# Attention: output gating moved beside the first maxima of the third tile, and the first unit's mask rows loaded in front of the second unit's inputs

## What was changed

`gate` goes from the second tile, where it stood in front of `low_keys`, to the third, where it stands in front of the selection of queries, and waits by the same rule for that tile. At the start of the stage the zeroing of `sel` and `veil` comes first on GpSimd and is no longer chained; the mask rows of unit 0 are loaded as soon as two of these four are zeroed, in front of the inputs and keys of unit 1. `identity` counts from a start value.

```diff
--- before.py
+++ after.py
@@ -80,10 +80,10 @@
         self.settle()
 
 
-def identity(nc, eng, ident, sem):
+def identity(nc, eng, ident, sem, start=0):
 
     eng.memset(ident[:, :], 0.0).then_inc(sem, 1)
-    eng.wait_ge(sem, 1)
+    eng.wait_ge(sem, start + 1)
     eng.affine_select(out=ident[:, :], in_=ident[:, :], compare_op=ALU.not_equal, fill=1.0, base=0,
                       pattern=[[-1, P]], channel_multiplier=1).then_inc(sem, 1)
 
@@ -698,7 +698,7 @@
             "mixed_ready", "tr_done", "tr_evac", "pv_done", "o_ready"))
         block = ctx.enter_context(nc.Block())
 
-        N_CONST = 6
+        N_SEL0, N_CONST = 2, 6
         N_IN, N_ROWS = 2 * 16, 4 * 16
         tile_rows = s["rows"].rearrange("b (h r) t -> (b h) r t", r=ROWS)
         unit = lambda name, w: s[name].rearrange("b (h w) t -> (b h) w t", w=w)
@@ -783,11 +783,13 @@
                 if left(u) >= 3:
                     inputs(1 - p, u + 3, False)
 
-            for p in two:
-                inputs(p, p, True)
-                keys(p, p, True)
+            inputs(0, 0, True)
+            keys(0, 0, True)
+            sp.wait_ge(const_ready, N_SEL0)
+            mask_rows(0, 0, True)
+            inputs(1, 1, True)
+            keys(1, 1, True)
             sp.wait_ge(const_ready, N_CONST)
-            mask_rows(0, 0, True)
             inputs(0, 2, False)
             every_unit(sp, step)
             for p in two:
@@ -798,14 +800,11 @@
 
         @block.gpsimd
         def _(pool):
-            identity(nc, nc.gpsimd, ident, const_ready)
-            ch = Chain(pool, const_ready, 2)
-            ch.settle()
+            for x in (sel[0], veil[0], sel[1], veil[1]):
+                nc.gpsimd.memset(x[:, :].bitcast(F32), 0.0).then_inc(const_ready, 1)
+            identity(nc, nc.gpsimd, ident, const_ready, N_CONST - 2)
             for p in two:
-                for x in (sel[p], veil[p]):
-                    ch.link(nc.gpsimd.memset(x[:, :].bitcast(F32), 0.0))
                 nc.gpsimd.memset(o[p][:, :], 0.0).then_inc(o_free[p], 16)
-                pool.wait_ge(o_free[p], 16)
 
             def beside_maxima(u, t):
 
@@ -859,13 +858,13 @@
                     beside_maxima(u, 0)
                     choose(i + p, 1 - p, u + 1, 2)
                 masked_sums(u, 0)
-                if not first:
-                    beside_first_maxima(u, 1, False)
-                    gate(i - 1, p, u - 2)
                 if left(u) >= 1:
                     beside_maxima(u, 1)
                     low_keys(i + p, 1 - p, u + 1)
                 masked_sums(u, 1)
+                if not first:
+                    beside_first_maxima(u, 2, False)
+                    gate(i - 1, p, u - 2)
                 if left(u) >= 2:
                     beside_maxima(u, 2)
                     choose(i + 1, p, u + 2, 0)
```

## What the kernel has to compute

```python
q, k, v = (hidden @ Wq), (hidden @ Wk), (hidden @ Wv)      # by heads: H=8, D=64, DV=128
...
rw = full.transpose(3, 1, 2, 0)                            # weights of the R=6 experts
mask = (rw != 0)
qe = einsum('hbtd,hde->hbte', q, Wq_exp)...  * mask        # expanded queries, keys
ke = einsum('hbtd,hde->hbte', k, Wk_exp)...  * mask
ve = v * mask
attn = softmax(einsum('rbqhd,rbkhd->rbhqk', qe, ke) / D ** 0.5)
o = einsum('rbhqk,rbkhd->rbqhd', attn, ve)
o = einsum('rbthd,rbth->bthd', o, rw)
g = hidden @ Wg
o = o * silu(g)                                            # the output gating
return o.reshape(b, t, VAL_DIM) @ Wo
```

## Where the time went without the edit

| | us |
|---|---|
| median of 3 runs | 2886.44 (2876.63 to 2888.24) |
| the profiled execution's own time | 2876.81 |
| its span | 2875.1 |
| busy: TensorE, VectorE, ScalarE, GpSimd | 2440.1, 1780.1, 1276.5, 1120.5 |

### Its profile

The page is one execution under the profiler, slowest core; times in us unless marked ns, Lnnn a source line. Parts: engine busy times, 40 slices in busy tenths (PEclk is TensorE's granted clock), DMA queues, the critical chain, the costliest instruction groups (busy, mean ns, idle before and its releaser), DMA issues. The chain is left out here.

```text
span 2875.1 us, 34327 instructions
## 1 busy us (share of the span) xinstructions
PE 2440.1 (85%) x10156; PEld 1654.3 (58%) x10156; DVE 1780.1 (62%) x2555; ACT 1276.5 (44%) x2546; POOL 1120.5 (39%) x1100
## 2 busy tenths in 40 slices
PE   7999949999999995972999997469898866699989
PEld 5778824444444443851888885335444315588767
DVE  4320239999999995651555553769989986311143
ACT  3222038888888883321555553643232113211121
POOL 0102036666666663535000001348998983111010
PEclk9999969999999997975999998689999998899979
DMA  5263343433433424836777773734444536200032
GB/s 183 78 180 119 95 105 108 111 102 104 122 105 104 123 66 132 311 140 241 229 229 230 228 233 125 233 113 164 171 156 155 178 120 183 66 22 22 8 102 66
DMA packets 269652, 399.91 MB, mean 139 GB/s; under 512 B 33392, under 2 KB 116352, under 8 KB 269536
## 3 DMA queue, kind: packets, MB, share of 16 engines
q1 hardware_dynamic: 234848, 347.64, 38.5%
q10 hardware_dynamic: 28704, 33.08, 3.4%
q0 software_dynamic: 5984, 17.73, 1.8%
HBM read 304.09 MB, written 94.31 MB: 139 GB/s over the span
## 5 line engine op out<-in xcount | busy, mean ns | idle before, releaser
L1021 ACT ACTIVATE attn_probs<-attn_ps_score,attn_nmax 128x512 f32<-128x512 f32 x512 | 343.2, 674 | 17.4 <-DVE attn_nmax L1095 17.4
L2479 PE MATMUL scan_ps_o<-scan_qs,scan_sel 128*128 128x512 f32 x512 | 266.8, 638 | 82.4 <-DVE scan_qs L2423 79.5
L2441 DVE TENSOR_TENSOR_SCAN scan_st<-scan_ps_dec,scan_kv 128x512 f32<-128x512 f32 x256 | 306.0, 1210 | 9.9 <-POOL scan_kv L2393 9.8
L929 PE MATMUL attn_ps_score<-attn_KK,attn_X 64*128 64x512 f32 x512 | 211.9, 465 | 20.3 <-ACT attn_probs L1021 19.8
L1109 DVE SCALAR_TENSOR_TENSOR attn_mixed<-attn_probs,attn_cf,attn_mixed 128x512 f32<-128x512 f32 x256 | 219.7, 858 | 9.1
L2479 PEld LDWEIGHTS scan_ps_o<-scan_qs,scan_sel 128*128 128x128 f32 x512 | 89.0, 194 | 231.4 <-DVE scan_qs L2423 151.3
L1084 DVE TENSOR_REDUCE attn_raw<-attn_ps_score 128x2 f32<-128x1024 f32 x128 | 156.3, 1221 | 55.1 <-PE attn_ps_score L929 54.5
L929 PE MATMUL attn_ps_score<-attn_KL,attn_X 64*128 64x512 f32 x512 | 171.6, 424 | 0.0
L85 POOL MEMSET head_ident<- 128x128 f32 x1 | 0.2, 204 | 439.5 <-POOLq L2827 439.5
L2393 POOL TENSOR_TENSOR scan_kv<-scan_vb,gla_gk 128x512 f32<-128x512 f32 x128 | 160.8, 1280 | 12.4 <-DMA scan_vb<-gv 5.5
L2393 POOL TENSOR_TENSOR scan_kv<-scan_vb,scan_gk 128x512 f32<-128x512 f32 x128 | 159.4, 1287 | 2.4 <-DVE scan_st L2441 2.4
(11 more groups left out here) (438 smaller groups left out, 6833.0 us busy)
## 6 DMA issues: line engine op xcount, KB each, us to landing
scan_vb<-gv SPq DMA_DIRECT2D x256, 256.0 KB
moe_raw<-in_L_ffn_gating SPq DMA_DIRECT2D x92, 512.0 KB
attn_spread<-rows SPq DMA_DIRECT2D x64, 384.0 KB
moe_raw<-in_L_ffn_linear SPq DMA_DIRECT2D x46, 512.0 KB, 5.4
rows_x<-out_zeros SPq DMA_DIRECT2D x23, 512.0 KB, 8.5
moe_xb<-rows_x SPq DMA_DIRECT2D x23, 512.0 KB, 6.2
rows_y<-moe_y ACTq DMA_DIRECT2D x23, 512.0 KB, 6.3
sg<-proj_tile SPq DMA_DIRECT2D x32, 256.0 KB, 2.0
```

Of the source, the lines that this page charges most:

```text
L929: last = nc.tensor.matmul(ps_score[n][:, j, :], weights, y[p][half, :], start=(r == 0), stop=(r == len(terms) - 1))
L1021: nc.scalar.activation(probs[b][:, at_j, :], ps_score[n][:, j, :], ACT.Exp, bias=nmax[b][:, at_j:at_j + 1], accum_out=Z[b][:, at_j:at_j + ...
L2441: V.tensor_tensor_scan(st[r][:, :], ps_dec[n % 2][:, :], kv[r][:, :], 0.0, ALU.mult, ALU.add).then_inc(st_ready, 1)
L2479: nc.tensor.matmul(ps_o[w][:, :], sel[:, P - GPH - GPH * d:2 * P - GPH - GPH * d], qs[i % RING][:, :], start=(d == 0), stop=(d == HALF - 1 ...
```

## Measured

Change in run time: -1.6%.

The changed kernel takes 2836.28 us (median of 4 runs, 2829.31 to 2841.26), the kernel before beside it 2882.37 us (2876.63 to 2888.24). The ratio is 0.9838, 95% interval 0.9806 to 0.9871: 46 us, or 1.6%, faster. 2840 us were forecast, in a range from 2826 to 2858.

The account below looks back on a forecast made before the run. The prediction took VectorE to set the pace in the attention stage's steady units, busy 614.40 of 635.00 us. From 2886 us it took 37 for the gate and 9 for the start: 2840 us, range 2826 to 2858.

Parts of the forecast that it names:

- The gate's term: Second tile of steady units: moving the gate away removes 1.25 us excess a unit, in 30 units, 37 us.
- both sides slowing down: Second tile: GpSimd and VectorE's mixing slow each other; mixing steps take 1.11 and 2.45 us, an undisturbed pair 1.54.
- The store of the gated output: Store, and the loads behind it, come about 3 us later in the unit; later units should not notice.
- No new overlap with mixing: Third tile: the gate runs beside the first maxima (1.22 us), the selection beside the second, so neither newly meets mixing.
- the strongest way to no gain: Third tile: the gate delays the selection into mixing, 1.25 us a unit back, leaving only the start's 9 us: 2877 us.
- The start: Start of attention stage: mask rows in front let TensorE start near 387, not 400.59; second unit's inputs limit gain to 9 us.

## Looking back

### Why the prediction was right, and where its steps missed

**The main cause.** GpSimd's 128x512 products and differences, which read and write SBUF, and VectorE's mixing step, which reads two operands from SBUF, do not run side by side: one waits until the other is through. Before, the gate (1.30 us) and the low keys behind it fell on the three mixing steps of the second tile; these took 1.11 + 2.45 us where undisturbed ones take 0.74 + 1.54, and VectorE, busy 614.40 of 635.00 us in the steady units, had no idle time to take it up. After, both GpSimd operations run beside VectorE's maxima, which read PSUM: the maxima stay at 1.22 us, and the second tile of a steady unit takes 5.05 us instead of 6.21. Over all units that is 34.2 us. With the low keys in their new place but the gate put right behind them, so again on the mixing, the tile took 5.92 us and the kernel 2863.37 us instead of 2836.28.

The ends of the operations show that it is waiting and not a slower rate. Where a first mixing step began under a GpSimd operation, it ended 0.55 us behind the end of GpSimd's record, in the old second tile (GpSimd to 717.24, mixing to 717.79) and in the new third (697.37, 697.92). So it was in every single mixing step of the trace before that began over 0.2 us ahead of such an end: 111 steps ended 0.545 to 0.555 us behind it, whether the two had overlapped for 0.20 or for 1.12 us. Where a pair of steps began under one, it ended 1.34 us behind it, both before (718.94, 720.28) and with the gate behind the low keys (704.41, 705.75). That is the undisturbed length, 0.74 or 1.54, counted from 0.2 us ahead of the end of the record. The other way round, the low keys that came during a mixing step took 1.74 us instead of 1.27. The Trainium skill, page "SBUF — State Buffer", section "SBUF: two separate sides", has the rule: VectorE and GpSimd share one pair of ports, held by an exclusive lock for a whole instruction, and a VectorE operation with two SBUF inputs takes it against a GpSimd operation that reads SBUF. These ends agree with it.

**The gate's term.** The prediction took 1.25 us of excess in the second tile from one unit and 30 units, 37 us. Measured over units 4 to 29 the tile lost 1.16 us, 1.21 in the even units and 1.10 in the odd ones, and over all units 34.2. The unit read was one of the longer kind. This step held in its mechanism and was 3 us too large. It spoke of both sides slowing down; the ends of the operations show that each waits for the other instead. The store of the gated output came 3.3 to 3.4 us later in its unit, as the prediction said, and the tiles of later units did not notice: the first tile stayed at 5.06 us.

**"No new overlap with mixing".** The prediction put the gate in the third tile at no cost, and this step failed in part. In every other unit the gate there starts 0.36 us behind the first maxima, in the units between 0.12. Where it starts late it still runs when VectorE comes to the small operation behind the maxima, which also reads two operands from SBUF: that takes 0.30 us instead of 0.16 and ends with the gate (695.75, 695.73). This operation releases the selection of the next queries, which so reaches further into the first mixing step. It had done so in these units before: the step took 0.93 us then and takes 1.04 now, against 0.74 undisturbed. In these units the third tile takes 5.36 us, before 5.19; in the units between it takes 5.06, before 5.05. Over units 1 to 31 the third tile costs 3.1 us more, 0.66 of them in the last unit. That is the mechanism which the prediction named as the strongest way to no gain; it is real, but it costs less than a tenth of what was feared (1.25 us a unit). Why the gate starts later in every other unit stays open.

**The start.** The prediction said that TensorE could start near 387 us, that the second unit's inputs would soon hold it, and that 9 us would be left. TensorE started at 385.05, the first maxima came 16.33 us earlier counted from the stage's first zeroing, and unit 0's first tile then took 12.34 us instead of 5.02, mainly because TensorE waited 5.97 us for the second unit's masked inputs. So the mechanism is shown. The size is known less well. From the first zeroing to unit 1's second tile the two traces with the old start took 68.6 and 65.3 us (the kernel before, and the gate moved alone), the three with the new one 59.6, 60.0 and 61.0: by the pair of traces taken, the start is worth 4.3 to 9.1 us, and the 9.1 of the changed kernel against the kernel before is the upper end. The kernel with the start alone changed measured 5 us less than before (ratio 0.9982, interval 0.9966 to 0.9998, so 1 to 10 us). The forecast of 9 lies within that, near its top.

**What the sum left out.** The trace before has four stretches at the lower of TensorE's two clocks (1.2 GHz instead of 2.4 GHz) in the fourth tile, which cost about 1.1 us each, 4.4 together; the changed kernel's has none there. They appeared in two traces with the gate in its old place (the kernel before, and the start changed alone) and in none of the three with the gate elsewhere, although in one of these (the gate behind the low keys) it still falls on the mixing. One trace of each does not settle whether the old place brings them on. In the two traces they make up for most of what the gate gave less than forecast: 34.2 - 3.1 + 9.1 + 4.4 - 0.1 = 44.5 us in the attention stage, where 37 + 9 = 46 were forecast and 46 lie between the medians. The gate by itself gave 31 us of the 37 in these traces, so that the total came so near is in part luck. Whether the median executions had such stretches too is not known, as a trace was kept of one execution of each kernel.

**Put together.** The gate moved alone took 38.6 us off, the start alone 5 us; together 44 of the measured 46. On top of the moved gate the start took 8.8 us off (2845.05 against 2836.28). Within the intervals the two parts add up.

### What to carry to other kernels

Where VectorE sets the pace, look for GpSimd operations whose span crosses a VectorE operation with two SBUF inputs; the sign is a mean well above an undisturbed one of the same shape (864 against 750 ns, 1747 against 1270), and the gain is the excess times its count, taken as a mean over all units and not from one. Place such GpSimd work beside VectorE operations that read PSUM, and let each piece be no longer than its slot and start with it, as a start 0.36 us late already pushed the next piece further into the mixing. Small loads that gate a stage go in front of the large ones of the next step, but the gain ends at whatever the engine needs next: here 16 us became 9 or less.

### What the runs showed of the hardware

- VectorE's maxima from PSUM (128x1024, 1.22 to 1.23 us) and GpSimd's SBUF operations beside them (1.27 us) do not slow each other: over all 256 maxima of the changed kernel's stage none took more than 1.23 us, and GpSimd's subtraction took 1.27 us at the start of the stage too, with VectorE idle. A mixing step with two SBUF operands and the same GpSimd operations wait for each other entirely.
- Small operations pay too: GpSimd's addition to `Z` on 128x2 elements took 0.20 us in unit 0's first tile, with no mixing beside it, and 0.66 to 0.71 us beside mixing. VectorE's small operation with two SBUF inputs (128x2) took 0.30 us under a gate and 0.16 us without.
- The lower clock came in a steady rhythm, at every second unit, 44.3 us apart, for one stretch (4 or 6 times in a row), and then stopped, in a loop that does the same work in each pass. In the unit looked at, before the fall TensorE had waited 0.65, 0.17 and 0.18 us for ScalarE's exponentials. What sets the rhythm off stays open.
